# Third-phase queries and keys projected feature-major, copied into the stacked rows by DMA, with part of the causal mask on VectorE

**Trace summary.** One profiled execution on the slowest core, in us unless ns is written; L12 is line 12 of the kernel. 1 busy time (PEld: TensorE's weight loads), 2 busy tenths in 40 slices (PEclk: granted clock), 3 DMA queues, 4 the chain that ended last, 5 costly groups with the idle time before them and its releaser, 6 DMA issues.

```text
span 810.7 us, 10327 instructions
## 1 busy us (share of the span) xinstructions
PE 771.6 (95%) x3898; PEld 540.0 (67%) x3898; DVE 454.1 (56%) x916; ACT 377.0 (46%) x654; POOL 265.7 (33%) x225
## 2 busy tenths in 40 slices
PE   6999998999999999998998999999999999999894
PEld 4568887888888888787887545655555454445773
DVE  5668865312123246213575887788877777154664
ACT  4545565332434333222434355555655656884112
POOL 2745547553464745335100301012102003021224
PEclk9999999999999999998998899999999999999998
DMA  8820001523223222200000110001000000000011
GB/s 335 335 113 5 1 1 47 203 79 105 90 78 117 86 108 78 79 0 1 1 2 1 55 42 2 1 3 51 2 1 1 2 1 2 13 0 1 1 40 65
DMA packets 11847, 43.56 MB, mean 54 GB/s; under 512 B 1971, under 2 KB 2867, under 8 KB 10518
## 3 DMA queue, kind: packets, MB, share of 16 engines
q1 hardware_dynamic: 11798, 42.91, 14.5%
HBM read 40.54 MB, written 2.10 MB: 53 GB/s over the span
## 4 chain that ended last, share of the span: by engine, by line
PE 85%; DVE 6%; POOL 3%; ACT 2%; issue 2%; DMA 1%; SPq 1%; POOLq 0%; DVEq 0%; PEldq 0%
PE psum L1213 10%; PE psum L1215 10%; PE psum L1214 10%; PE psum L1471 9%; PE psum L1371 9%; PE psum L1483 8%; PE psum L1244 6%; PE psum L1246 6%; PE psum L1245 6%; PE psum L1218 6%; PE psum L1374 2%; PE psum L1474 2%; DVE rowmax L715 2%; DMA wo_raw<-in_wo 1%; POOL wo_raw L1097 1%
## 5 line engine op out<-in xcount | busy, mean ns | idle before, releaser
L715 DVE TENSOR_REDUCE rowmax<-psum 128x1 f32<-128x512 f32 (+3 forms) x304 | 185.6, 657 | 47.5 <-PE psum L1374 32.1
L1036 ACT ACTIVATE probs<-psum 128x512 f32<-128x512 f32 x288 | 162.1, 602 | 101.9 <-PE psum L1471 61.5
L1055 POOL TENSOR_TENSOR rstd<-ve,mhalf 128x1 f32<-128x1 f32 x64 | 36.8, 575 | 328.1 <-DVE ve L539 319.9
L1371 PE MATMUL psum<-kt,qt 128*128 128x512 f32 (+3 forms) x384 | 128.7, 392 | 0.2
L1471 PE MATMUL psum<-qt,kt 128*128 128x512 f32 x288 | 124.7, 455 | 1.1 <-issue 0.6
L1090 POOL TENSOR_TENSOR wf_lo<-wf_raw,wf_hi 128x1536 fp32r<-128x1536 f32 x28 | 98.1, 3504 | 77.3 <-ACT wf_hi L836 77.2
L1471 PEld LDWEIGHTS psum<-qt,kt 128*128 128x128 f32 x288 | 54.1, 192 | 59.8 <-ACT probs L1036 48.3
L611 DVE TENSOR_TENSOR hid<-silu,psum 128x512 f32<-128x512 f32 x28 | 19.2, 687 | 128.3 <-PE psum L1246 117.4
L1244 PE MATMUL psum<-mt_hi,wf_hi 128*128 128x512 f32 x224 | 87.6, 391 | 0.3 <-PE psum L1215 0.3
L1246 PE MATMUL psum<-mt_hi,wf_lo 128*128 128x512 f32 x224 | 87.2, 389 | 0.0
L1245 PE MATMUL psum<-mt_lo,wf_hi 128*128 128x512 f32 x224 | 87.2, 389 | 0.0
(11 more groups left out here) (160 smaller groups left out, 1381.9 us busy)
## 6 DMA issues: line engine op xcount, KB each, us to landing
wf_raw<-in_wf SPq DMA_DIRECT2D x28, 768.0 KB, 4.2
wo_raw<-in_wo SPq DMA_DIRECT2D x9, 1024.0 KB, 11.7
x<-in_x SPq DMA_DIRECT2D x8, 256.0 KB, 10.6
wq_raw<-in_wq SPq DMA_DIRECT2D x8, 256.0 KB, 5.8
out<-x SPq DMA_DIRECT2D x8, 256.0 KB, 2.0
we_raw<-in_we SPq DMA_DIRECT2D x4, 382.0 KB, 3.3
wkv_raw<-in_wkv SPq DMA_DIRECT2D x1, 1088.0 KB, 5.1
qbias<-in_c_qbias SPq DMA_DIRECT2D x1, 768.0 KB, 7.4
```

Of the source, the lines that this page charges most:

```text
L715: dve.tensor_reduce(rowmax[:, b, part, q, j:j + nh], s1_bank(use)[:, 0:nh * kw].rearrange("p (h k) -> p h k", h=nh), X, ALU.max)\
L1036: act.activation(probs[:, use % P_BUFS, :], s2_bank(use), ACT.Exp).then_inc(p_ready, 1)
L1371: ins = pe.matmul(dst[:, i * kw:(i + 1) * kw], qt[:, j + i, cols(t)], kt[:, q, k0:k0 + kw], start=(i == 0), stop=not diagonal, skip_group_ ...
```

**Old kernel.**

| | before |
|---|---|
| median of 3 runs | 809.8 us (808.12 to 811.07) |
| profiled execution | 812.53 us, span 810.7 us |
| TensorE busy (matmul) | 771.6 us, 95% |
| VectorE busy | 454.1 us, 56% |
| ScalarE busy | 377.0 us, 46% |
| GpSimd busy | 265.7 us, 33% |
| mean granted TensorE clock | 0.982 |

**Computes.**

```python
def _L1_attn_ref(hidden_states, Wqkv, Wo):
    qkv = hidden_states @ Wqkv
    q = qkv[..., :nH * d].reshape(B, S, nH, d)
    k = qkv[..., nH * d:nH * d + d]
    v = qkv[..., nH * d + d:]
    scores = jnp.einsum('bqhd,bkd->bhqk', q, k) * scale
    alibi = slopes[:, None, None] * (pos_k - pos_q).astype(jnp.float32)
    causal = pos_k <= pos_q
    scores = jnp.where(causal[None, None], scores + alibi[None], NEG_INF)
    probs = jax.nn.softmax(scores, axis=-1)
    attn = jnp.einsum('bhqk,bkd->bqhd', probs, v).reshape(B, S, H)
    return attn @ Wo

x = x + _layernorm(_L0_attn_ref(_layernorm(x), ...))
x = x + _layernorm(_L0_ffn_ref(_layernorm(x), ...))
x = x + _layernorm(_L1_attn_ref(_layernorm(x), L1_attn_Wqkv, L1_attn_Wo))
x = x + _layernorm(_L1_ffn_ref(_layernorm(x), ...))
```

**Change tried.** Queries, keys and values are projected feature-major, by halves of 512 tokens: a chunk `n` is the 128 features of eight heads for one half, with the weight's columns reordered. ScalarE writes the scaled high part, VectorE the low part. Instead of transposes and copies, DMA moves them into the rows of `qt`: SyncE's queue the first high part and half of the low one, ScalarE's queue the second high part and the other half. ALiBi rows come by DMA from constants. Keys are projected seven times side by side, so that high and low parts are written in place. Values are transposed back. Where the maximum is of one head's piece on the diagonal, VectorE adds the mask in the instruction that takes the maximum, and TensorE's mask product is left out. The stacked rows number 112 instead of 128. Three score buffers serve the early maxima too, where there were two. The new GpSimd order, the constants and the removed loops are left out here.

```diff
-STK = 64
 BIAS_ROWS = 6
-QHI, QLO = BIAS_ROWS, BIAS_ROWS + 2 * D1
+PD = 2 * D1
+BIAS_AT, LOW_A, HIGH2, LOW_B = 32, 48, 64, 96
+STK = LOW_B + D1
+SPAN = S // 2
+CHUNKS = HID // P
+CHUNK_ROWS = PAIRS * SPAN * D1 // P
+QKV = HID + P
+EARLY_SHARES = (6, 6, 6, 8)
...
+        def masked_on_dve(t, n):
+            q, j, nh, k0, kw, part = pieces[t][n]
+            return nh == 1 and k0 + kw == (t + 1) * P
...
-            return S1[use % (S1_BUFS if use >= s1_first else 2)]
+            return S1[use % S1_BUFS]
...
+            sp.wait_ge(down_done, 2 * NJ)
+            sp.wait_ge(rows_ready, 2)
+            sp.dma_start(f32(qt[BIAS_AT:BIAS_AT + D1, :, span(0)]), f32(rows[:, 0:CHUNK_ROWS])).then_inc(qrow_in, 16)
+            def high_in(n):
+                sp.wait_ge(q_hi_ready, n + 1)
+                if n >= CHUNKS:
+                    sp.wait_ge(q_in[n % CHUNKS], 64)
+                sp.dma_start(f32(qt[0:PD, pairs(n), span(n // CHUNKS)]), f32(q_high_of(n))).then_inc(q_in[n % CHUNKS], 16)
+            def low_a_in(n):
+                sp.wait_ge(q_low_ready, n + 1)
+                sp.dma_start(f32(qt[LOW_A:LOW_A + D1, pairs(n), span(n // CHUNKS)]), f32(q_low_of(n)[0:P // 2]))\
+                  .then_inc(q_in[n % CHUNKS], 16)
+            def key_rows_in(h):
+                sp.wait_ge(k_hi_ready, h + 1)
+                sp.dma_start(f32(kt[BIAS_AT:BIAS_AT + D1, :, span(h)]), f32(k_rows[:, h, :])).then_inc(kt_in, 16)
+            key_rows_in(0)
+            high_in(0)
+            for n in range(1, 2 * CHUNKS):
+                high_in(n)
+                low_a_in(n - 1)
+                if n == CHUNKS:
+                    sp.wait_ge(kt_in, 16)
+                    key_rows_in(1)
+                    sp.wait_ge(qrow_in, 16)
+                    sp.dma_start(f32(qt[BIAS_AT:BIAS_AT + D1, :, span(1)]), f32(rows[:, CHUNK_ROWS:2 * CHUNK_ROWS]))\
+                      .then_inc(qrow_in, 16)
+            low_a_in(2 * CHUNKS - 1)
+            sp.dma_start(wo1_raw[:], A["wo1"]).then_inc(wo1_in, 16)
...
-            def q_low(t):
-                dve.wait_ge(q_hi_ready, t + 1)
-                s = qs[:, t % 2, :, :]
-                dve.scalar_tensor_tensor(s[:, :, QLO:QLO + D1], QP[t % 2].rearrange("p (h d) -> p h d", d=D1), SCALE,
-                                         f32(s[:, :, QHI:QHI + D1]), ALU.mult, ALU.subtract).then_inc(qs_ready, 1)
-            def k_low(t):
-                dve.wait_ge(k_hi_ready, t + 1)
-                for r in range(2):
-                    ins = dve.tensor_tensor(ks[:, t % 2, r, QHI + D1:QLO], KVP[:, 0:D1],
-                                            f32(ks[:, t % 2, r, QHI:QHI + D1]), ALU.subtract)
-                    ins.then_inc(ks_ready, 1)
-            def q_turned(t, g):
-                dve.wait_ge(qtr_done, 4 * t + g + 1)
-                dve.tensor_copy(qt[:, 4 * g:4 * g + 4, cols(t)],
-                                STKT[g % 2].rearrange("p (j n) -> p j n", j=4)).then_inc(qt_dve, 1)
+            def q_low(n):
+                dve.wait_ge(q_hi_ready, n + 1)
+                dve.scalar_tensor_tensor(q_low_of(n), QP[n % 2], SCALE, f32(q_high_of(n)), ALU.mult, ALU.subtract)\
+                   .then_inc(q_low_ready, 1)
+            def k_low(h):
+                dve.wait_ge(k_hi_ready, h + 1)
+                r = slice(HIGH2, HIGH2 + PD)
+                for p in range(2):
+                    ins = dve.scalar_tensor_tensor(kt[r, p, span(h)], KVP[h][r, :], kpick[r, p:p + 1],
+                                                   f32(kt[r, p, span(h)]), ALU.mult, ALU.subtract)
+                ins.then_inc(k_ready, 1)
...
-                    dve.tensor_reduce(rowmax[:, b, part, q, j:j + nh],
-                                      s1_bank(use)[:, 0:nh * kw].rearrange("p (h k) -> p h k", h=nh), X, ALU.max)\
-                       .then_inc(s1_read, 1)
+                    if masked_on_dve(t, n):
+                        dve.tensor_tensor_reduce(s1_bank(use)[:, 0:kw], s1_bank(use)[:, 0:kw], late[:, BANK - kw:BANK],
+                                                 1.0, -3e38, ALU.add, ALU.max, rowmax[:, b, part, q, j:j + 1])\
+                           .then_inc(s1_read, 1)
...
+            def early_maxima(place):
+                for item in early[place]:
+                    row_maxima(*item)
+            pre_stats(2, 4)
+            pre_stats(2, 5)
+            pre_norm(2, 4)
+            q_low(0)
+            pre_stats(2, 6)
+            pre_norm(2, 5)
+            pre_lo(2, 4)
+            pre_stats(2, 7)
+            pre_norm(2, 6)
+            pre_lo(2, 5)
+            pre_norm(2, 7)
+            q_low(1)
+            pre_lo(2, 6)
+            q_low(2)
+            pre_lo(2, 7)
+            dve.wait_ge(tab_in, 96)
+            k_low(0)
+            q_low(3)
+            for f in range(CHUNKS):
+                q_low(CHUNKS + f)
+                if f == CHUNKS - 1:
+                    k_low(1)
+                early_maxima(f)
...
+            def q_high(n):
+                act.wait_ge(q_done, n + 1)
+                split_hi(q_high_of(n), QP[n % 2], q_hi_ready, SCALE)
+                act.wait_ge(q_hi_ready, n + 1)
+                if n >= CHUNKS:
+                    act.wait_ge(q_in[n % CHUNKS], 64)
+                act.dma_start(f32(qt[HIGH2:HIGH2 + PD, pairs(n), span(n // CHUNKS)]), f32(q_high_of(n)))\
+                   .then_inc(q_in[n % CHUNKS], 16)
+            def low_b_in(n):
+                act.wait_ge(q_low_ready, n + 1)
+                act.dma_start(f32(qt[LOW_B:LOW_B + D1, pairs(n), span(n // CHUNKS)]), f32(q_low_of(n)[P // 2:P]))\
+                   .then_inc(q_in[n % CHUNKS], 16)
+            def keys_values(h):
+                act.wait_ge(kv_done, h + 1)
+                if h:
+                    act.wait_ge(v_turned, h)
+                act.activation(kv[:], KVP[h], ACT.Copy).then_inc(kv_copied, 1)
+                for p in range(2):
+                    r = slice(0, STK)
+                    ins = act.activation(kt[r, p, span(h)], KVP[h][r, :], ACT.Copy, scale=kpick[r, p:p + 1])
+                ins.then_inc(k_hi_ready, 1)
+            def values_in(h):
+                act.wait_ge(v_turned, h + 1)
+                act.activation(vals[:, HALF * h:HALF * (h + 1), 0:D1],
+                               VT.rearrange("p (t n) -> p t n", t=HALF)[:, :, BIAS_AT:BIAS_AT + D1], ACT.Copy)\
+                   .then_inc(v_ready, 1)
             for t in range(HALF, NT):
                 post_apply(1, t, Y1[:, t - HALF, :])
+            act.wait_ge(tab_in, 96)
+            act.wait_ge(pads_ready, 1)
+            keys_values(0)
+            q_high(0)
+            pre_hi(2, 4)
+            values_in(0)
+            q_high(1)
+            low_b_in(0)
+            pre_hi(2, 5)
+            q_high(2)
+            low_b_in(1)
+            pre_hi(2, 6)
+            low_b_in(2)
+            pre_hi(2, 7)
+            q_high(3)
+            keys_values(1)
+            low_b_in(3)
+            q_high(4)
+            values_in(1)
+            for n in range(CHUNKS + 1, 2 * CHUNKS):
+                q_high(n)
+                low_b_in(n - 1)
+            low_b_in(2 * CHUNKS - 1)
...
-                diagonal = k0 + kw == (t + 1) * P
+                diagonal = k0 + kw == (t + 1) * P and not masked_on_dve(t, n)
                 for i in range(nh):
-                    ins = pe.matmul(dst[:, i * kw:(i + 1) * kw], qt[:, j + i, cols(t)], kt[:, q, k0:k0 + kw],
+                    ins = pe.matmul(dst[:, i * kw:(i + 1) * kw], qt[0:STK, j + i, cols(t)], kt[:, q, k0:k0 + kw],
...
+            def project(h, k, dst, w):
+                pe.matmul(dst, wkv_hi[:, k, w], mt_hi[:, k, span(h)], start=(k == 0), stop=False)
+                pe.matmul(dst, wkv_hi[:, k, w], mt_lo[:, k, span(h)], start=False, stop=False)
+                return pe.matmul(dst, wkv_lo[:, k, w], mt_hi[:, k, span(h)], start=False, stop=(k == KC - 1))
+            def queries(n, ks):
+                if ks[0] == 0 and n >= 2:
+                    pe.wait_ge(q_low_ready, n - 1)
+                f = n % CHUNKS
+                for k in ks:
+                    ins = project(n // CHUNKS, k, QP[n % 2], slice(f * P, (f + 1) * P))
+                if ks[-1] == KC - 1:
+                    ins.then_inc(q_done, 1)
+            def keys(h):
+                for k in range(KC):
+                    ins = project(h, k, KVP[h], slice(HID, QKV))
+                ins.then_inc(kv_done, 1)
+            def turn_values(h):
+                pe.wait_ge(kv_copied, h + 1)
+                if h:
+                    pe.wait_ge(v_ready, h)
+                for t in range(HALF):
+                    ins = turn(VT[:, t * P:(t + 1) * P], kv[:, t * P:(t + 1) * P])
+                ins.then_inc(v_turned, 1)
+            def early_items(place):
+                for t, n in early[place]:
+                    if n < len(pieces[t]):
+                        q, j, nh, k0, kw, part = pieces[t][n]
```

(178 more changed lines are left out.)

130 lines of the change are left out of this document (25 added, 105 removed).

**After the run.** The kernel now needs 0.78% less time.

The changed kernel took 803.8 us (median of 9 runs, 801.8 to 807.5) beside 810.1 us for the kernel before: a ratio of 0.9922, 95% interval 0.9903 to 0.9942. It is faster by 6.3 us, where 27 us had been forecast, and lies just above the range of 764 to 802. The profiled executions differ by 10.1 us of span, 3.8 us more than the medians (the one before took 812.5 us, the one after 802.4), so a line of this table is good to one or two microseconds.

What follows compares the result with a forecast made beforehand. The prediction took TensorE to bound both the stage from first projection to first score product and the attention. From 810 us it took 15 us for the stage and 12 for the attention, giving 783 us, range 764 to 802.

Steps and rivals of the forecast that it cites:

- Direction: Whole kernel: faster by over 0.3% at chance 0.86, within 0.3% at 0.03, slower by over 0.3% at 0.11.
- TensorE's saving in the projection: Projection stage: query transposes and narrow products go, wide products and value transposes come; 19 us less on TensorE.
- The 3 us for restarts: Projection stage: perhaps 3 us saved from TensorE restarts behind the 32 groups of query transposes.
- I give 4 us back: Projection stage: 4 us lost to waits for DMA copies and VectorE's low parts, and restarts at half clock; 15 us gained.
- restarts at half clock: Projection stage: TensorE, idle during the new waits, restarts at half clock, as before the change; within the 4 us.
- I count 12 us: Attention: 128 mask products at 0.11 us save 14 us, counted as 12 because VectorE is already close to full.
- The rival that makes it slower: Attention: add-and-maximum takes twice 0.66 us, 83 us more on VectorE, about 825 us; slower by over 0.3% at 0.11.

**Why the prediction was right and wrong.**

**Direction and TensorE's saving in the projection: right.** The forecast was 783 us, by 15 us in the projection stage and 12 in the attention; measured were 803.8 us against 810.1. In the profiled executions the stage gained 6.9 us and the attention 2.8, so that 8.1 us are missing in the one and 9.2 in the other: two steps failed, about equally. One is the price of the DMA copies, which filled the DMA engines; the other is that TensorE alone was taken to pace the attention, where VectorE's maxima pace it too. The work taken from TensorE was sized well: transposes of queries and narrow key and value products gone, wide ones added, was put at 19 us less, and TensorE's busy time in the stage fell from 66.95 to 47.19 us, by 19.8. The 3 us for restarts among the 19 had no row and were not measured apart, so it is the sum that is confirmed.

**"I give 4 us back" for the new waits: wrong, mostly through the copies.** TensorE's idle time in the stage rose from 6.5 to 19.3 us, by 12.9, so that the stage got shorter by 6.9 us only (73.4 to 66.5). What had been transposes on TensorE became some 6 MB of copies through the DMA engines, and these ran full: a share of 0.96 over the stage, about 130 GB/s, 256 KB landing after 7 to 9 us. Three transfers make up 30.4 us of the stage's chain of waits. With half of the copies left out and TensorE's products unchanged in form, DMA on that chain fell to 5.5 us, 256 KB landed after 4.2 us, no wait for a query copy was left, the stage took 61.4 us and the kernel 797.4 us. The prediction counted the bytes of the copies and never divided them by a rate. An estimate by the rate measured here: the 6.3 MB of query copies and 1 MB of ALiBi rows are 56 us at 130 GB/s, which all but fills the 58 us that the forecast left the stage.

Not all of the idle time is the copies'. In the changed kernel TensorE waited 10.7 us for DMA and some 8.6 us for VectorE (3.1 for the keys' low part, 2.6 for the maxima of tile 1, 1.5 for its shift, and smaller ones); with half of the copies it still stood idle for 14.6 us of the stage, some 12 of it for VectorE (2.6 of these the experiment's own). So of the 8.1 us missing here 5.1 came back with half of the copies gone, and 3.0 did not. The 6.2 us ahead of the first score product come partly from order: a 1 MB weight load was issued ahead of the maxima's rows, which return by DMA. With that load behind them the wait was 3.4 us, the first score product came 2.2 us earlier, and the kernel took 799.3 us, with an interval that overlaps the changed kernel's.

**The clock: little changed.** The prediction named restarts at half clock. The mean granted clock of the stage was 0.91 before and 0.90 after, and TensorE fell to the 1.2 GHz level after idle stretches in both: before, it was busy 2.9 of the 4 us from 436 us and the clock 0.50 from 440 to 448; after, it was busy 1.4 of the 4 us from 424 us and the clock 0.50 from 432 to 440. In the attention the changed kernel fell once more, to 0.57 from 456 to 460 us, which the kernel before did not.

**"I count 12 us" for the masks in the attention: wrong in both terms.** The 128 mask products were put at 0.11 us each, 14 us, and the instruction that adds the mask and takes the maximum at about the old price, with 2 us off for a busy VectorE. In the trace of the kernel before, the distance from a mask's start to the next product's is 0.075 us on average, 9.6 us in all; the 0.03 us a mask that the prediction added for a slower restart had no row. Three kernels measure it from the first score product to the last copy of the attention's output: masks on TensorE 296.7 us, masks in VectorE's instruction 292.4, no masks 288.5. The products are thus worth 8.1 us, 63 ns each, and VectorE's instruction takes 3.9 us back: 710 ns instead of 685 at 512 elements, 586 instead of 552 at 384, and a read of the accumulator of 143 ns behind each. Net 4.2 us between the first two; beside the kernel before (295.2 us) the changed one gained 2.8, and the 1.5 us between the two kernels with masks on TensorE are not explained.

**The main cause in the attention: VectorE's maxima pace it together with TensorE.** The prediction took the attention to be bound by TensorE, whose records cover 291.2 of its 295.2 us. They cover 286.6 of 292.4 us after the change as well, though fewer products run: the records overlap and hide that the next weight load waits for a score buffer. Weight loads of the score products for the maxima waited 5.5 us for VectorE's maxima before and 20.0 us after, and these products with their masks held TensorE for 84.6 us before and still 83.0 without the masks. With no masks and the maxima cut to 128 columns a head, TensorE's and ScalarE's work being the same, these waits fell from 16.9 to 0.7 us and the stretch by another 12.7 us, from 288.5 to 275.8. Work moved from TensorE to VectorE is paid for there.

**The rival that makes it slower was far too dear.** The strongest way to a slower end had the new instruction at twice the maximum's time and a total of 825 us; it is 4 to 6% longer, with the read behind it.

**Left open.** Why these copies move only about 130 GB/s with full engines was not tried: their rows are 2 KB and land in 16 or 32 partitions, and the runs separate neither. A full share does not fix the rate: from 432 to 436 us, mostly a weight load from HBM, the same engines moved 282 GB/s at a share of 1.03. Nor is it shown how the remaining 14.6 us of TensorE's idle time with half of the copies would fall under another order of the engines.

**What to carry to other kernels.**

Work taken off a busy engine is a gain only after its new place has been priced: bytes divided by the rate that such copies reach, and the queue that they form for small transfers behind them. A second issuing queue adds no DMA engines. An engine whose records fill the page may still be waiting; look at what its weight loads wait for, and at the engine that frees its banks, before its work is counted as time.

**What the runs showed of the hardware.**

With the score products cut from 112 to 64 rows and half of the copies gone, TensorE's granted clock stood at 0.50, the 1.2 GHz level, from about 430 to 510 us with its records filling most of the stretch, and the runs took 858 to 935 us; with 112 rows, 48 of them zero, and the same copies it was 1.00 from 440 us on and the kernel took 797.4 us. The runs show the pair, not the reason.

A zeroing of 48 partitions on GpSimd kept a VectorE normalization of SBUF data at 3.13 us, else 0.55: it ended at 387.37 us, 0.2 us after the first zeroing instruction (3.6 us from 383.59). The Trainium skill, "SBUF — State Buffer", section "Who interferes with whom", says that VectorE in its two-port modes and GpSimd exclude each other for a whole instruction. This row fits, though the trace does not show in which mode the normalization ran.
